# A fused four-layer attention kernel: two program blocks joined into one, and an MLP's closing products split by pair of batches

## The chip, the cores and the metric

The kernel runs on all eight cores of one Trainium2 chip. Every core holds the same weights and computes four of the 32 batches by itself; the cores exchange nothing. The metric is device time in microseconds of the slowest core. The kernel before took 234.85 us in the median of three runs (234.16 to 236.66). The profiled execution that all rows below come from took 234.6 us; its slowest core is core 6, with a span of 233.0 us from its first to its last instruction.

Engines are called as in the profile: PE (matrix products; PEld is its weight load), DVE (vector), ACT (scalar, with activation tables), POOL (GpSimd) and SP (which issues DMAs). Each has its own instruction stream. They meet only at semaphores.

## The reference

Four cross-attention layers follow each other on x (32 batches x 64 tokens x 256 features), with a context of the same shape. Only layer L1's end and layer L2's start matter for the change:

```
# end of layer L1 (its two attention parts have made x)
h = layer_norm(x) ; x = x + gelu(h @ w_fc1 + b_fc1) @ w_fc2 + b_fc2      # w_fc1: 256x1024, w_fc2: 1024x256
# start of layer L2, grouped attention: 32 query heads of 8 dims, 8 key/value heads
q = x @ Wq + bq ; k = ctx @ Wk + bk ; v = ctx @ Wv + bv
scores = q k^T * scale + mask ; attn = softmax(scores) ; out = (attn v) @ Wo + bo
x = layer_norm(out + x)
```

L0 (a convolution-like attention) and L1's two attention parts come before; L3 (attention of the latents over context and latents, then an MLP) comes after.

## The kernel before

**Tiling.** A core's four batches are two pairs of 128 tokens (PAIRS = 2, P = 128). Activations lie as 128 tokens x 256 features for each pair, or turned, as 128 features x 256 tokens. Products with L1's and the MLPs' weights are made three times in reduced-precision fp32: a value is split into a high part (a rounded copy) and a low part (the rest), and hi x hi, lo x hi and hi x lo are added up in PSUM.

**Weights.** 40 blocks of 128x1024 stream in by SP. ACT writes each block's high half (`high`, L607). POOL writes its low half by a subtraction (`low`, L320 in the first part, L1061 in the last part): one 128x1024 instruction with both inputs in SBUF. Blocks 36 to 39 (`LATE_BLOCKS`) belong to the last layer's MLP. ACT makes their high halves in the first part; POOL makes their low halves in the last part (`low(len(BLOCKS))` and so on).

**Order.** Nothing schedules at run time. Each part is a function with a `nc.Block()` in which every engine's program is written out: `phase_first` (L0, L1) walks lists of steps (`STEPS`, `SCALAR_STEPS`, `VECTOR_STEPS`, `POOL_STEPS`), `phase_last_layers` (L2, L3) is written line by line. Between the blocks all engines drain and meet at a barrier; SP then clears the first part's semaphores (`Mem.__exit__`, L109).

**The end of the first part.** `("up", 0, 0)` and `("up", 0, 1)` are h @ w_fc1: four fills of PSUM, each of which ACT turns into gelu values (L641). For each, DVE makes the high part (L828, a cast, 128x512 from SBUF to SBUF) and the low part (L830, a subtraction of two SBUF tensors) and counts up `act_ready`. `("down", 0, 0)` and `("down", 0, 1)` are the products with w_fc2 (`by_tokens`, L419). A block has four slices f; a slice and a pair have three products. PE waits for `act_ready` 1, 1, 2, 2 (block 0) and 3, 3, 4, 4 (block 1). 48 products end in one PSUM bank for both pairs, and `("add", 0, 0)` on DVE (L865) adds them to x for both.

**The start of the last part.** PE turns x (`turn_input`, L1088), opens the scores with the mask (`grouped_masks`, L1102), makes queries (`grouped_queries`, in L1082) and scores (`grouped_scores`, L1112) of pair 0, then of pair 1. For each of four units (a batch each) DVE takes the maximum (L1398) and subtracts it (L1400), both out of PSUM; ACT takes the exponent (L1323), PE turns it (L1127), and so on to the grouped context (L1143, L1148). Pair 1's masks overwrite PSUM banks 4 to 7, in which the turned input and the queries lie, so they wait for ACT's moves of the queries. POOL's program in this part begins with `one`, the residual additions (L1066) and the low halves of blocks 36 and 37 (L1061).

Of the kernel before, what the change touches and what calls it, by code (L numbers as in the profile page):

```python
# [19 lines left out]
HG = 4  # L20
# [12 lines left out]
def first_phase_steps():  # L33
# [21 lines left out]
    return s + [("up", 0, 0), ("up", 0, 1), ("down", 0, 0), ("down", 0, 1), ("add", 0, 0)]  # L55
# [39 lines left out]
class Mem:  # L95


    def __init__(self, nc, tag, psum=None):
        self.nc, self.tag, self.psum, self.stack, self.banks, self.sems = nc, tag, psum, ExitStack(), 0, []
# [5 lines left out]
    def __exit__(self, *a):  # L105
        numbers = sorted(s.num for s in self.sems)
        while numbers:
            run = [n for i, n in enumerate(numbers) if n == numbers[0] + i]
            self.nc.sync.sem_clear(range(run[0], run[-1] + 1))  # L109
            numbers = numbers[len(run):]  # L110
        return self.stack.__exit__(*a)

    def sb(self, name, shape, dt=F32):
        return self.stack.enter_context(self.nc.sbuf_tensor(f"{self.tag}_{name}", shape, dt))
# [60 lines left out]
def phase_first(nc, A, G):  # L175
    q_scale = float(K1) ** -0.5
    with Mem(nc, "first", G.psum) as m:

        w0 = m.sb("w0", [P, 4, P])
        w_vo, o_bias0 = m.sb("w_vo", [P, P]), m.sb("o_bias0", [P, 1])  # L180
        ctx_tok = m.sb("ctx_tok", [P, PAIRS, D])
        stats, mv, rstd = m.sb("stats", [P, 2 * PAIRS, 6]), m.sb("mv", [P, 2 * PAIRS, 2]), m.sb("rstd", [P, 2 * PAIRS])
        x_minus_mean, x_minus_shift = m.sb("x_minus_mean", [P, PAIRS]), m.sb("x_minus_shift", [P, PAIRS])
        normed0 = G.normed0

        (mix, prob0, prob0_t, y_sb), (ot_hi, ot_lo, act_raw) = m.pile("first_then_contexts",
            [("mix", [P, PAIRS, 2, D], F32), ("prob0", [P, PAIRS, 2, 2, D], F32), ("prob0_t", [P, 2, 2, D], F32), ("y_sb", [P, PAIRS, 2, P], F32)],
            [("ot_hi", [P, 2, HG, TOK], F32R), ("ot_lo", [P, 2, HG, TOK], F32R), ("act_raw", [P, 2, 2, TOK], F32)])
        nmax0, sum0, inv0 = m.sb("nmax0", [P, PAIRS, 2, 2]), m.sb("sum0", [P, PAIRS, 4]), m.sb("inv0", [P, PAIRS, 4])

        ctx_hi, ctx_lo = m.sb("ctx_hi", [P, KT, TOK], F32R), m.sb("ctx_lo", [P, KT, TOK], F32R)
        feat_hi, feat_lo = m.sb("feat_hi", [P, KT, TOK], F32R), m.sb("feat_lo", [P, KT, TOK], F32R)
        normed = m.sb("normed", [P, PAIRS, D])
        x_stats, x_mv, x_rstd = m.sb("x_stats", [P, PAIRS, 6]), m.sb("x_mv", [P, PAIRS, 2]), m.sb("x_rstd", [P, PAIRS])
        (v_parts,), (v_spread,) = m.pile("parts_then_spread", [("v_parts", [LAYERS * H1, 2, K1], F32)], [("v_spread", [P, H1 * K1], F32)])
        o_rows = m.sb("o_rows", [P, 3, D])

        k_sb, v_sb = shaped(G.keys_place[:, :], (P, H1, NB, KP)), shaped(G.values_place[:, :], (P, NG, PAIRS, HG * K1))
        k2_sb, own2, own4 = m.sb("k2_sb", [P, TOK]), m.sb("own2", [P, 16]), m.sb("own4", [P, 4])
        q_sb, prob, pt = m.sb("q_sb", [P, 2, HG, TOK]), m.sb("prob", [P, 2, HG, 2, T]), m.sb("pt", [P, 2, HG, 2, PAIRS, T])  # L200
# [12 lines left out]
        t_bank, o_bank = t_ps.rearrange("p h r t -> p (h r t)"), o_ps.rearrange("p r d -> p (r d)")
        weight_ps, bias_ps = s_bank[0][:, 0:P], t_bank[:, 0:1]
        mix_ps = [[bank[:, 0:D] for bank in two] for two in (c_bank, (t_bank, o_bank))]
        y_ps, o0_ps = shaped(o_bank, (P, PAIRS, 2, P)), [t_bank[:, 0:D], o_bank[:, 0:D]]
        s0_ps = [[shaped(bank, (P, 2, D)) for bank in two] for two in (s_bank, c_bank)]
        prob0_ts = [prob0_t, prob0_t1]
        f_ps, feat_ps = ([bank[:, at] for bank in (t_bank, s_bank[0])] for at in (slice(0, TOK), slice(TOK, 2 * TOK)))

        w0_in, x_in, ctx_in, ctxf_in, cols_in, rows_in = m.sem_list(
            "w0_in x_in ctx_in ctxf_in cols_in rows_in")
        ident_step, v_in, v_apart, v_kept, v_spread_in, x_opened, ctx_high, ctx_split = m.sem_list("ident_step v_in v_apart v_kept v_spread_in x_opened ctx_high ctx_split")
        half_made, eps_added, stats_done, mv_done, rstd_done, normed0_done = m.sem_list("half_made eps_added stats_done mv_done rstd_done normed0_done")
        x_means_turned, x_shifts_made = m.sem_list("x_means_turned x_shifts_made")
        w_vo_psum, w_vo_done, mix_psum, mix_act, mix_dve, s0_psum, max0_done, exp0_done, inv0_done, prob0_done = m.sem_list(
            "w_vo_psum w_vo_done mix_psum mix_act mix_dve s0_psum max0_done exp0_done inv0_done prob0_done")
        t0_psum, t0_act, t0_dve, y_psum, y_done, o0_psum, x0_done = m.sem_list("t0_psum t0_act t0_dve y_psum y_done o0_psum x0_done")
        fill_psum, rows_used = m.sem_list("fill_psum rows_used")
        fill_moved = [m.sem(f"fill_moved{n}") for n in range(2)]  # L230
        x_added, xs_done, xm_done, xr_done, xn_done, feat_psum, feat_high, feat_raw, feat_ready = m.sem_list(
            "x_added xs_done xm_done xr_done xn_done feat_psum feat_high feat_raw feat_ready")
        s_psum, max_done, shifted, exp_done, sum_done, inv_done, prob_ready = m.sem_list(
            "s_psum max_done shifted exp_done sum_done inv_done prob_ready")
        t_psum, pt_zero, pt_act, pt_dve, c_psum, ot_high, ot_ready = m.sem_list("t_psum pt_zero pt_act pt_dve c_psum ot_high ot_ready")
        act_high, act_ready = m.sem_list("act_high act_ready")
# [1391 lines left out]
```

## Time and profile before

| | |
|---|---|
| runs | 234.85 us median of 3 (234.16 to 236.66) |
| profiled execution | 234.6 us; span of its slowest core (6) 233.0 us; other cores 230.6 to 232.6 us |
| PE busy | 214.2 us, 92% of the span |
| DVE, ACT, POOL busy | 146.5 us (63%), 127.4 us (55%), 119.0 us (51%) |
| granted TensorE clock | 1.000 on core 6; 0.999 or 1.000 on every core |
| DMA | 27.82 MB; nearly nothing moves after 150 us of the span |

The shares are means over 233 us. The change concerns some 25 us of it, from 157 us to 180 us of the span; there the timelines of the engines, set beside each other, tell more than the shares. Times in the rows count from the span's start. A busy PE instruction is drawn about 0.28 us long though the next one starts 0.12 us after it, since they are pipelined.

### The profile page before, as it was taken

To read this page: it belongs to the slowest core of one execution; us is meant where nothing else is said; L and a number is where in the kernel's file an instruction comes from. 1 tells how busy PE (TensorE), PEld (TensorE's weight loads), DVE (VectorE), ACT (ScalarE), POOL (GpSimd) and SP (SyncE) were. 2 spreads that over 40 slices of the span, in tenths; PEclk is the share of its full clock that TensorE was granted. 3 is DMA by queue.
4 is the path that set the end of the run, shared out by engine and by line. 5 is a ranking of instruction groups with operands and counts; after the bars stand their busy time and mean duration, and the time that the engine had idled before them with its cause. 6 is when DMAs were issued, how large, how long until landed. Compare 5 with 4: busy or idle time off the path is not lost. (4 is left out here: it accounts for less than half of the span.)

```text
span 233.0 us, 5249 instructions; the slowest of 8 cores (230.6 to 233.0 us)
## 1 busy us (share of the span) xinstructions
PE 214.2 (92%) x2118; PEld 191.6 (82%) x2118; DVE 146.5 (63%) x299; ACT 127.4 (55%) x235; POOL 119.0 (51%) x86
## 2 busy tenths in 40 slices
PE   7689999998999999999999999799776899789994
PEld 7569887897999999889898999589655777577994
DVE  0589667416666655784668764555279786997371
ACT  2359946266957466646774465659157213652540
POOL 4263999943448367994576765760370068201100
PEclk9999999999999999999999999999999999999999
DMA  5995975279342776899355113200000000000001
GB/s 115 295 321 206 276 257 183 90 217 323 110 167 90 185 178 160 160 267 341 127 183 180 27 68 98 85 0 3 1 0 0 3 3 1 3 4 3 0 3 45
DMA packets 9883, 27.82 MB, mean 119 GB/s; under 512 B 1697, under 2 KB 3074, under 8 KB 9602
## 3 DMA queue, kind: packets, MB, share of 16 engines
q1 hardware_dynamic: 9426, 26.86, 38.6%
q10 hardware_dynamic: 432, 0.61, 1.1%
q8 instruction: 17, 0.28, 0.5%
q14 instruction: 8, 0.07, 0.1%
HBM read 27.19 MB, written 0.28 MB: 118 GB/s over the span
## 5 line engine op out<-in xcount | busy, mean ns | idle before, releaser
L320 POOL TENSOR_TENSOR g_w_lo<-g_w_raw,g_w_hi 128x1024 fp32r<-128x1024 f32 x35 | 84.0, 2420 | 43.6 <-ACT g_w_hi L607 43.6
L607 ACT ACTIVATE g_w_hi<-g_w_raw 128x1024 fp32r<-128x1024 f32 x40 | 41.5, 1064 | 3.3 <-PE psum L400 2.5
L419 PE MATMUL psum<-g_w_hi,first_ot_hi 128*128 128x256 f32 x80 | 23.4, 292 | 0.0
L419 PE MATMUL psum<-g_w_hi,first_ot_lo 128*128 128x256 f32 x80 | 22.6, 282 | 0.0
L419 PE MATMUL psum<-g_w_lo,first_ot_hi 128*128 128x256 f32 x80 | 22.5, 281 | 0.0
L852 DVE SCALAR_TENSOR_TENSOR first_ot_lo<-psum,g_cols,first_ot_hi 128x256 fp32r<-128x256 f32 x32 | 13.3, 476 | 7.7 <-ACT first_ot_hi L708 7.7
L631 ACT ACTIVATE first_q_sb<-psum,g_cols 128x256 f32<-128x256 f32 x32 | 13.2, 474 | 7.9 <-PE psum L387 7.9
L387 PE MATMUL psum<-first_feat_hi,g_w_hi 128*128 128x256 f32 x80 | 16.6, 289 | 0.0
L387 PE MATMUL psum<-first_feat_hi,g_w_lo 128*128 128x256 f32 x80 | 16.0, 281 | 0.0
L387 PE MATMUL psum<-first_feat_lo,g_w_hi 128*128 128x256 f32 x80 | 15.9, 281 | 0.0
L488 PE MATMUL psum<-first_pt,g_values_place 128*128 128x128 f32 x128 | 15.7, 276 | 0.1
L708 ACT ACTIVATE first_ot_hi<-psum,g_cols 128x256 fp32r<-128x256 f32 x32 | 13.0, 486 | 4.4 <-PE psum L488 4.3
L419 PEld LDWEIGHTS psum<-g_w_hi,first_ot_hi 128*128 128x128 f32 x80 | 15.1, 189 | 0.2
L788 DVE TENSOR_SCALAR g_keys_place<-psum,g_cols 128x128 f32<-128x128 f32 x32 | 9.0, 344 | 10.0 <-PE psum L387 10.0
L488 PEld LDWEIGHTS psum<-first_pt,g_values_place 128*128 128x128 f32 x128 | 14.9, 192 | 0.3 <-issue 0.3
L419 PEld LDWEIGHTS psum<-g_w_lo,first_ot_hi 128*128 128x128 f32 x80 | 15.1, 188 | 0.0
L419 PEld LDWEIGHTS psum<-g_w_hi,first_ot_lo 128*128 128x128 f32 x80 | 15.1, 188 | 0.0
L821 DVE TENSOR_TENSOR g_values_place<-psum,first_v_spread 128x512 f32<-128x512 f32 x16 | 11.0, 688 | 6.4 <-PE psum L400 6.1
L387 PE MATMUL psum<-first_ctx_hi,g_w_hi 128*128 128x256 f32 x64 | 13.4, 291 | 1.0 <-DVE g_w_lo L749 0.9
L691 ACT ACTIVATE psum<-psum 128x520 f32<-128x520 f32 x8 | 4.7, 588 | 16.0 <-DVE psum L836 16.0
L400 PE MATMUL psum<-g_w_hi,first_ctx_hi 128*128 128x512 f32 x32 | 13.2, 414 | 0.2 <-DVE g_values_place L821 0.2
L387 PEld LDWEIGHTS psum<-first_feat_hi,g_w_hi 128*128 128x128 f32 x80 | 12.3, 188 | 0.8 <-issue 0.4
(213 smaller groups left out, 544.7 us busy)
## 6 DMA issues: line engine op xcount, KB each, us to landing
g_w_raw<-in_stream SPq DMA_DIRECT2D x40, 512.0 KB, 5.1
first_v_spread<-v_rows SPq DMA_DIRECT2D x2, 1024.0 KB, 6.9
g_wq<-in_wq SPq DMA_DIRECT2D x2, 256.0 KB
g_wo<-in_wo SPq DMA_DIRECT2D x2, 256.0 KB
first_o_rows<-in_o_rows SPq DMA_DIRECT2D x1, 384.0 KB, 5.9
first_ctx_tok<-in_ctx_tok ACTq DMA_DIRECT2D x1, 256.0 KB, 5.9
g_x_res<-in_x_tok SPq DMA_DIRECT2D x1, 256.0 KB, 5.7
g_ctx_f<-in_ctx_f ACTq DMA_DIRECT2D x1, 256.0 KB, 8.0
```

The costliest lines, as they stand in the source:

```text
L320: pool.tensor_tensor(lo, G.w_raw[:, n % RAW_RING, :], hi.bitcast(F32), ALU.subtract).then_inc(G.low_by_pool, 1)
L387: mm = pe.matmul(fill_ps[f % 2][:, i * TOK:(i + 1) * TOK], w, x, start=(t == 0), stop=(t == 3 * KT - 1))
L400: mm = pe.matmul(fill_ps[f % 2], x, w, start=(k == 0 and t == 0), stop=(k == KT - 1 and t == 2))
L419: mm = pe.matmul(o_ps[:, p, :], x, w, start=(step[2] == 0 and first + f == 0 and p == 0 and t == 0), stop=final)
L488: mm = pe.matmul(c_ps[:, h, :, u, :], v_sb[:, g, u, h * K1:(h + 1) * K1], pt[:, n % 2, h, u, :, :].rearrange("p r t -> p (r t)"), start=Tr ...
L607: act.activation(halves(n)[0], G.w_raw[:, n % RAW_RING, :], ACT.Copy).then_inc(G.w_high, 1)
L631: last = act.activation(q_sb[:, n % 2, h, :], fill_ps[f % 2][:, i * TOK:(i + 1) * TOK], ACT.Identity, bias=col(G, "bq", a * H1 + HG * g + h))
L691: act.activation(s_two, s_two, ACT.Exp, scale=q_scale).then_inc(exp_done, 1)
L708: last = act.activation(ot_hi[:, j % 2, h, :], c_ps[:, h, :, :, :].rearrange("p r u t -> p (r u t)"), ACT.Identity, bias=col(G, "bias_v", ...
L788: last = dve.tensor_scalar(turned_batches(k_sb[:, h, :, 0:T])[:, u], fill_ps[f % 2][:, at:at + P].rearrange("p (r t) -> p r t", t=T), col( ...
L821: dve.tensor_tensor(v_sb[:, n, p, :], fill_ps[f % 2], v_spread[:, n * HG * K1:(n + 1) * HG * K1], ALU.add).then_inc(fill_moved[f % 2], 1)
L852: last = dve.scalar_tensor_tensor(ot_lo[:, j % 2, h, :], c_ps[:, h, :, :, :].rearrange("p r u t -> p (r u t)"), col(G, "bias_v", a * H1 + ...
```

## The change

1. Both parts run in one block. `phase_first` and `phase_last_layers` return five programs each, and `build` puts them end to end on every engine. The barrier between them is gone, and so is the clearing of semaphores there; both parts' semaphores are cleared at the very end. The SBUF space of the first part is given to the last part as before (`Mem.free`).
2. The MLP's second block of products goes by pair: pair 0's 12 products first. Pair 1's 12 come in two lots of six between the steps of pair 0's grouped attention. Each pair has its own PSUM bank and semaphore (`down_ps`, `down_done`).
3. The addition to x, the turning of x, and the moves of turned features and queries are done by pair as well.
4. On POOL the low halves of blocks 36 and 37 now stand directly behind the first part's program, ahead of the residual additions; `one` comes after these.

The diff, without the changed indentation and without the wrapping of functions:

```diff
-    return s + [("up", 0, 0), ("up", 0, 1), ("down", 0, 0), ("down", 0, 1), ("add", 0, 0)]
+    return s + [("up", 0, 0), ("up", 0, 1), ("down", 0, 0), ("down", 0, 1)]
...
+    down_ps = [o_ps[:, 0, :], c_bank[1][:, 0:D]]
+    down_done = [m.sem(f"down_done{p}") for p in range(PAIRS)]
...
+    def down(pe, j, f, p):
+        n = NBLOCK["down", 0, j]
+        hi, lo = (t.rearrange("p (f c) -> p f c", c=D)[:, f, :] for t in halves(n))
+        x_hi, x_lo = (t[:, j * FT // 2 + f, p * P:(p + 1) * P] for t in (act_hi, act_lo))
+        if (f, p) == (0, 0):
+            wait_block(pe, G, n)
+        pe.wait_ge(act_ready, (j * FT // 2 + f) // 2 + 1)
+        for t, (x, w) in enumerate(split_products(x_hi, x_lo, hi, lo)):
+            mm = pe.matmul(down_ps[p], x, w, start=(j == 0 and f == 0 and t == 0), stop=(j == 1 and f == FT // 2 - 1 and t == 2))
+        if j and f == FT // 2 - 1:
+            mm.then_inc(down_done[p], 1)
+        elif f == FT // 2 - 1 and p == PAIRS - 1:
+            mm.then_inc(rows_used, 1)
...
             if kind == "down":
-                by_tokens(step, *(t.rearrange("p f (r n) -> p f r n", r=PAIRS) for t in (act_hi, act_lo)), n * FT // 2, range(FT // 2))
+                pe.wait_ge(x_added, LAYERS)
+                for f in range(FT // 2):
+                    for p in range(PAIRS if n == 0 else 1):
+                        down(pe, n, f, p)
...
# phase_last_layers
-    f_ps, q2_ps = [banks[n][:, 0:TOK] for n in (4, 5)], [banks[n][:, D:D + P] for n in (6, 7, 4, 5)]
+    f_ps, q2_ps = [[banks[n][:, 0:P] for n in at] for at in ((4, 5), (6, 7))], [banks[n][:, D:D + P] for n in (4, 5, 6, 7)]
...
# POOL
-        pool.memset(one[:, :], 1.0).then_inc(one_made, 1)
-        pool.wait_ge(f_psum, KT)
-        for p in range(PAIRS):
-            pool.tensor_tensor(G.x_res[:, p, :], G.x_res[:, p, :], G.o_const2[:, :], ALU.add).then_inc(residual_made, 1)
         low(len(BLOCKS))
         low(len(BLOCKS) + 1)
+        for p in range(PAIRS):
+            pool.wait_ge(f_psum, p + 1)
+            pool.tensor_tensor(G.x_res[:, p, :], G.x_res[:, p, :], G.o_const2[:, :], ALU.add).then_inc(residual_made, 1)
+        pool.memset(one[:, :], 1.0).then_inc(one_made, 1)
...
# PE
-        turn_input()
         grouped_masks(0)
+        turn_input(0)
+        for f in range(2):
+            G.down(pe, 1, f, 1)
         grouped_queries(0)
+        for f in range(2, FT // 2):
+            G.down(pe, 1, f, 1)
         grouped_scores(0)
+        turn_input(1)
         grouped_queries(1)
         grouped_masks(1)
         grouped_scores(1)
...
# ACT
+        act.wait_ge(f_psum, 1)
+        move_features(0, 0).then_inc(f_act, 1)
+        move_query(0)
+        act.wait_ge(f_psum, 2)
+        move_features(1, 0)
+        move_features(1, 1).then_inc(f_act, 1)
+        move_query(2)
+        move_query(3)
         exponent(0)
...
# DVE
+        def add_hidden(p):
+            dve.wait_ge(G.down_done[p], 1)
+            dve.wait_ge(G.x_opened, LAYERS + 1)
+            dve.tensor_tensor(G.x_res[:, p, :], G.down_ps[p], G.x_res[:, p, :], ALU.add).then_inc(x_final, 1)
-        dve.wait_ge(f_psum, 2)
-        dve.tensor_copy(feat_f[:, 1, :], f_ps[1]).then_inc(f_dve, 1)
+        add_hidden(0)
+        dve.wait_ge(f_psum, 1)
+        dve.tensor_copy(feat_f[:, 1, 0:P], f_ps[0][1]).then_inc(f_dve, 1)
         dve.wait_ge(q_psum, 2)
         dve.tensor_scalar(q2_sb[:, 0, :, 1, :], q2_ps[1].rearrange("p (b t) -> p b t", b=2), SCORE_SCALE, G.query_cols[:, 1:2], ALU.mult, ALU.add).then_inc(q_dve, 1)
+        add_hidden(1)
...
# build
+        with Mem(nc, "first", G.psum) as first, Mem(nc, "last", G.psum) as last:
+            first_sync, first_gpsimd, first_tensor, first_scalar, first_vector = phase_first(nc, A, G, first)
+            first.free()
+            last_sync, last_gpsimd, last_tensor, last_scalar, last_vector = phase_last_layers(nc, G, layer2, layer3, out, last)
+            with nc.Block() as block:
+                @block.sync
+                def _(sp):
+                    first_sync(sp)
+                    last_sync(sp)
...
```

PE's order at the seam, before: the last of the 48 products with w_fc2 (reading `first_ot_hi` and `first_ot_lo`, the halves of the gelu values), the leave of one block and the entry of the next, then pair 0 and pair 1 of the grouped attention. `g_mask_split` is the mask, `last_feat_f` the turned x, `last_q_sb` the queries.

```order
L419 MATMUL psum<-g_w_hi,first_ot_lo 128x256
L269 UNCONDITIONAL_BRANCH
L1078 UNCONDITIONAL_BRANCH
L1088 MATMUL psum<-g_ident,g_x_res 128x128 x4
L1102 MATMUL psum<-g_mask_split,g_pick 128x512 x4
L1082 MATMUL psum<-last_feat_f,g_wq 128x128 x4
L1112 MATMUL psum<-g_values_place,last_q_sb 128x256 x8
L1082 MATMUL psum<-last_feat_f,g_wq 128x128 x4
L1102 MATMUL psum<-g_mask_split,g_pick 128x512 x4
L1112 MATMUL psum<-g_values_place,last_q_sb 128x256 x8
```

The same place on PE now: L284 are the products with w_fc2, L1115 the masks, L1100 the turning of x, L1094 the queries, L1125 the scores. Each line of dots stands for the rest of six products.

```order
L284 MATMUL psum<-g_w_hi,first_ot_lo 128x256
L1115 MATMUL psum<-g_mask_split,g_pick 128x512 x4
L1100 MATMUL psum<-g_ident,g_x_res 128x128 x2
L284 MATMUL psum<-g_w_hi,first_ot_hi 128x256
...
L1094 MATMUL psum<-last_feat_f,g_wq 128x128 x4
L284 MATMUL psum<-g_w_hi,first_ot_hi 128x256
...
L1125 MATMUL psum<-g_values_place,last_q_sb 128x256 x8
L1100 MATMUL psum<-g_ident,g_x_res 128x128 x2
L1094 MATMUL psum<-last_feat_f,g_wq 128x128 x4
L1115 MATMUL psum<-g_mask_split,g_pick 128x512 x4
L1125 MATMUL psum<-g_values_place,last_q_sb 128x256 x8
```

The masks of pair 0 moved ahead of the turning of x; the turning is done for one pair at a time; twelve products that stood ahead of the seam stand in two lots around pair 0's queries.

POOL's order at the seam, before: the last low half of the first part (L320), an addition to x (L334), the seam, `one`, the residual additions (L1066), and the low halves of blocks 36 and 37 (L1061).

```order
L320 TENSOR_TENSOR g_w_lo<-g_w_raw,g_w_hi 128x1024
L334 TENSOR_TENSOR g_x_res<-g_x_res,first_o_rows 128x512
L269 UNCONDITIONAL_BRANCH
L1032 UNCONDITIONAL_BRANCH
L1063 MEMSET last_one 1x128
L1066 TENSOR_TENSOR g_x_res<-g_x_res,g_o_const 128x256 x2
L1061 TENSOR_TENSOR g_w_lo<-g_w_raw,g_w_hi 128x1024 x2
L1037 TENSOR_SCALAR last_ln_rstd<-last_ln_mv 128x1
```

POOL now:

```order
L340 TENSOR_TENSOR g_w_lo<-g_w_raw,g_w_hi 128x1024
L354 TENSOR_TENSOR g_x_res<-g_x_res,first_o_rows 128x512
L1074 TENSOR_TENSOR g_w_lo<-g_w_raw,g_w_hi 128x1024 x2
L1080 TENSOR_TENSOR g_x_res<-g_x_res,g_o_const 128x256 x2
L1081 MEMSET last_one 1x128
L1050 TENSOR_SCALAR last_ln_rstd<-last_ln_mv 128x1
```

The two low halves (L1074) moved ahead of the residual additions, and nothing but their high halves holds them back any more.

## Rows read from the trace of the kernel before

**Rows 1.** The chain that ended last: start us, us, what.
```profile
170.47 1.24 DVE last_rmax L1398
...
178.90 1.24 DVE last_soft L1400
```

**Rows 2.** PE's timeline: start us, us, engine, line, operation, out<-in, xcount [idle before <-releaser].
```profile
159.31 0.28 PE L419 MATMUL psum<-g_w_hi,first_ot_hi 128*128 128x256 f32 x1
...
164.95 0.29 PE L419 MATMUL psum<-g_w_hi,first_ot_lo 128*128 128x256 f32 x1
166.29 0.63 PE L1088 MATMUL psum<-g_ident,g_x_res 128*128 128x128 f32 x4 [1.06 <-PEq L269]
166.68 1.17 PE L1102 MATMUL psum<-g_mask_split,g_pick 128*128 128x512 f32 x4
167.68 1.05 PE L1082 MATMUL psum<-last_feat_f,g_wq 128*128 128x128 f32 x8
169.27 1.15 PE L1112 MATMUL psum<-g_values_place,last_q_sb 32*128 32x256 f32 x16 [0.54 <-DVE last_q_sb L1460]
170.35 1.16 PE L1082 MATMUL psum<-last_feat_f,g_wq 128*128 128x128 f32 x8
...
173.09 1.15 PE L1112 MATMUL psum<-g_values_place,last_q_sb 32*128 32x256 f32 x16
```

**Rows 3.** ACT's timeline.
```profile
157.40 1.06 ACT L607 ACTIVATE g_w_hi<-g_w_raw 128x1024 fp32r<-128x1024 f32 x1
...
160.24 1.06 ACT L607 ACTIVATE g_w_hi<-g_w_raw 128x1024 fp32r<-128x1024 f32 x1
...
166.74 0.38 ACT L1352 ACTIVATE last_feat_f<-psum 128x256 f32<-128x256 f32 x1 [3.23 <-PE psum L1088]
...
171.10 0.81 ACT L1356 ACTIVATE last_q_sb<-psum,g_query_cols 128x128 f32<-128x128 f32 x2 [2.40 <-PE psum L1082]
```

**Rows 4.** DVE's timeline.
```profile
158.01 0.69 DVE L830 TENSOR_TENSOR first_ot_lo<-first_act_raw,first_ot_hi 128x512 fp32r<-128x512 f32 x1
159.22 0.43 DVE L828 CAST first_ot_hi<-first_act_raw 128x512 fp32r<-128x512 f32 x1 [0.52 <-ACT first_act_raw L641]
...
160.84 0.69 DVE L830 TENSOR_TENSOR first_ot_lo<-first_act_raw,first_ot_hi 128x512 fp32r<-128x512 f32 x1
165.27 0.69 DVE L865 TENSOR_TENSOR g_x_res<-psum,g_x_res 128x512 f32<-128x512 f32 x1 [3.73 <-PE psum L419]
...
175.26 1.21 DVE L1398 TENSOR_REDUCE last_rmax<-psum 128x16 f32<-128x1024 f32 x1
...
186.09 0.42 DVE L1419 TENSOR_TENSOR g_x_res<-psum,g_x_res 128x256 f32<-128x256 f32 x1 [0.36 <-PE psum L1082]
```

**Rows 5.** POOL's timeline at the seam.
```profile
166.25 0.19 POOL L1063 MEMSET last_one<- 1x128 f32 x1 [10.43 <-POOLq L269]
...
168.39 4.66 POOL L1061 TENSOR_TENSOR g_w_lo<-g_w_raw,g_w_hi 128x1024 fp32r<-128x1024 f32 x2
```

**Rows 6.** Core 6, DVE and POOL timelines around 102 us.
```profile
102.42 2.25 DVE L796 TENSOR_SCALAR g_keep<-g_mask_t 64x4 f32<-64x4 int32 x1
...
99.93 4.72 POOL L320 TENSOR_TENSOR g_w_lo<-g_w_raw,g_w_hi 128x1024 fp32r<-128x1024 f32 x2 [0.22 <-ACT g_w_hi L607]
```

**Rows 7.** Core 0, DVE and POOL timelines around 13 us.
```profile
12.97 0.54 DVE L777 TENSOR_TENSOR first_ctx_lo<-g_ctx_f,first_ctx_hi 128x128 fp32r<-128x128 f32 x1
13.64 1.21 DVE L749 TENSOR_TENSOR g_w_lo<-g_w_raw,g_w_hi 128x1024 fp32r<-128x1024 f32 x1
...
12.87 0.48 POOL L329 TENSOR_TENSOR first_v_parts<-first_v_parts 32x128 f32<-32x128 f32 x1 [3.56 <-DMA first_v_parts<-in_v_rows]
13.66 3.44 POOL L320 TENSOR_TENSOR g_w_lo<-g_w_raw,g_w_hi 128x1024 fp32r<-128x1024 f32 x1 [0.30 <-ACT g_w_hi L607]
```

**Rows 8.** The instructions of L109: engine, operation, count, min/median/max ns.
```profile
L109 SPq EVENT_SEMAPHORE_RANGE_CLEAR  x3: 52/108/173, 166.3 to 233.0; - x3
```

**Rows 9.** Busy time by engine in two stretches, with PEclk (the granted clock).
```profile
159.30:165.30 6.00, 5.94 (x50) 5.72 (x48) 2.19 (x5) 3.79 (x5) 0.00 (x0) 1.00 0.01 3
165.30:170.40 5.10, 3.57 (x33) 2.94 (x33) 1.44 (x3) 0.75 (x2) 3.59 (x4) 1.00 0.01 2
```

More of the change, by code:

```diff
@@ new lines, in copies_by_dve, with pair_tokens, sync, gpsimd @@
+    def copies_by_dve(unit):
+        return sum(1 for n in range(unit + 1) if n not in BY_ACT)
+    def pair_tokens(p):
+        return slice(p * P, (p + 1) * P)
+    def sync(sp):
+        for p in range(PAIRS):
+            sp.wait_ge(result_done, p + 1)
+            sp.dma_start(out[:, p, :], G.x_res[:, p, :]).then_inc(G.stored, 16)
+        sp.wait_ge(G.stored, 16 * PAIRS)
+    def gpsimd(pool):
+        def scale_ln(p):
+            r = ln_rstd[:, p:p + 1]
+            pool.wait_ge(ln_aggr, p + 1)
+            pool.tensor_scalar(r, ln_mv[:, p, 1:2], 1e-6, None, ALU.add).then_inc(ln_eps, 1)
+            pool.wait_ge(ln_eps, p + 1)
+            pool.tensor_tensor(r, r, G.minus_half[:, 0:1], ALU.pow).then_inc(ln_ready, 1)
+        def latents(p):
+            pool.wait_ge(ln_done, p + 1)
+            pool.tensor_tensor(G.x_res[:, p, :], ln_out[:, p, :], w.affine[:, 0, :], ALU.mult).then_inc(scaled, 1)
+            pool.wait_ge(scaled, 2 * p + 1)
+            pool.tensor_tensor(G.x_res[:, p, :], G.x_res[:, p, :], w.affine[:, 1, :], ALU.add).then_inc(scaled, 1)
+            pool.wait_ge(scaled, 2 * p + 2)
+            pool.tensor_tensor(attn[:, p, :], G.x_res[:, p, :], w.o_bias[:, :], ALU.add).then_inc(bias_added, 1)
+        def scale_rms(p):
+            r = rms_rstd[:, p:p + 1]
+            pool.wait_ge(rms_sum, p + 1)
+            pool.tensor_scalar(r, square_sum[:, p:p + 1], 1.0 / D, 1e-6, ALU.mult, ALU.add).then_inc(rms_eps, 1)
+            pool.wait_ge(rms_eps, p + 1)
+            pool.tensor_tensor(r, r, G.minus_half[:, 0:1], ALU.pow).then_inc(rms_ready, 1)
+        def low(n):
+            at = n % RING
+            pool.wait_ge(G.w_high, n + 1)
+            pool.tensor_tensor(G.w_lo[:, at, :], G.w_raw[:, n % RAW_RING, :], G.w_hi[:, at, :].bitcast(F32), ALU.subtract).then_inc(G.low_by_pool, 1)
+        low(len(BLOCKS))
+        low(len(BLOCKS) + 1)
+        for p in range(PAIRS):
+            pool.wait_ge(f_psum, p + 1)
+            pool.tensor_tensor(G.x_res[:, p, :], G.x_res[:, p, :], G.o_const2[:, :], ALU.add).then_inc(residual_made, 1)
+        pool.memset(one[:, :], 1.0).then_inc(one_made, 1)
+        scale_ln(0)
+        latents(0)
+        scale_ln(1)
+        latents(1)
+        low(len(BLOCKS) + 2)
+        low(len(BLOCKS) + 3)
+        for p in range(PAIRS):
+            scale_rms(p)
```

2274 lines of the change are left out of this document (1116 added, 1158 removed).

## The prediction

> **What bounds the kernel now.** I read the chain of waits first, since it says where a microsecond counts. At the seam it runs through PE, and from 170.47 us to the end of the fourth subtraction at 180.14 through DVE's maxima and subtractions, back to back [rows 1]. So the change is worth what it moves those DVE instructions: for pair 0 the first maximum at 170.47, for pair 1 the third at 175.26 [rows 1, 4]. The time goes on from the third, since the fourth unit and the rest follow it unchanged. Second I read PE's timeline for the way from the products with w_fc2 to the first maximum [rows 2]: 48 products from 159.31 to 164.95, 0.12 us each; an idle of 1.06 us, in which DVE adds (0.69 us, from 165.27 [rows 4]) and the barrier passes (165.96 to 166.29, 0.33 us); then turning, masks, queries, scores. Third come DVE and POOL, each beside the other [rows 4 to 7], because the change moves two POOL instructions.
>
> **The seam, if no engine disturbed another.** Pair 0 needs 36 of the 48 products first, so its last one starts at 159.31 + 35 x 0.12 = 163.51 and ends at 163.80. DVE's addition for a pair costs 0.42 (the same form, [rows 4]), not 0.69: done at about 164.26. That is hidden, since PE meanwhile opens the masks, 1.00 us (166.68 to 167.68 [rows 2]), from 163.63 to 164.63. Turning one pair is half of 0.39 us and a start, 0.25; the turned x reaches ACT 0.45 after the start (166.29 to 166.74 [rows 2, 3]), so at 165.08, and is moved by 165.46 (0.38 [rows 3], taken whole though the new move is half as wide; DVE's half runs beside it). PE fills this with six products, 0.72, until 165.60: nothing lost. Queries to scores took 1.59 (167.68 to 169.27, DVE's move included [rows 2]): 167.19. In that gap PE issues the queries (about 0.9) and the other six products (0.72), until 167.21. The scores then take 1.15 and hand over in 0.05 [rows 1, 2]: first maximum at **168.41, 2.06 us earlier** than 170.47. DVE's addition for pair 1 (0.42) falls into its wait ahead of this.
>
> Pair 1 gains less. PE goes on 1.08 after the scores' start (169.27 to 170.35 [rows 2]), at 168.29; the turned x reaches ACT at 168.74, and both halves are now moved by ACT, one after the other: 0.81 by the nearest row, two moves of 128x128 [rows 3]. Queries start at 169.60. From there to the end of pair 1's scores it was 3.89 (170.35 to 173.09 + 1.15 [rows 2]): 173.49, so DVE can begin at 173.54. DVE itself would be free at 168.41 + 4.79 = 173.20 (4.79 from 170.47 to 175.26). It waits 0.34, and the third maximum moves from 175.26 to 173.54: **-1.72 us**.
>
> **The end.** Clearing semaphores took 0.05, 0.11 and 0.17 us [rows 8], and two clears stood at the end. Now three do; I add 0.15 (0.05 to 0.2). So far -1.57 us.
>
> **The moved POOL instructions.** This decides it. Before, the low halves of blocks 36 and 37 came at 168.39, behind the barrier, while POOL had idled 10.43 us, from 155.82 [rows 5]. Now each starts as soon as its high half is there: ACT ends those at 158.46 and 161.30 [rows 3]. That is beside DVE's casts and subtractions of the gelu values, which run until 161.53 with POOL silent [rows 4, 5]. The trace shows what such neighbours do. At 102.42 DVE's tiny 64x4 tensor_scalar inside SBUF took 2.25 us; it ended at 104.67 as POOL's subtraction (99.93 + 4.72 = 104.65) ended [rows 6]. On core 0 a 128x128 subtraction of two SBUF tensors started beside POOL, took 0.54 and ended 0.16 after it. The other way round, POOL's subtraction started 0.02 after DVE's L749 and took 3.44, not 2.35: it ended 2.25 after DVE did [rows 5, 7]. Whoever is first is served whole. DVE's maxima out of PSUM show nothing of the kind: 1.24 beside POOL at 170.47, 1.21 without it at 175.26 [rows 1, 4, 5].
>
> No row has a 128x512 cast beside POOL; its nearest kin is the tensor_scalar, which did wait. The Trainium skill (SBUF — State Buffer, Who interferes with whom) says that DVE and GpSimd share one pair of ports under an exclusive lock, and counts casts and two-input subtractions in SBUF among the holders: by that rule, both forms wait here, and rows 6 and 7 agree with it.
>
> With it: DVE's second subtraction holds until 158.70 [rows 4]; POOL's first, asked at 158.54, ends 2.25 later, at 160.95. DVE's third cast, asked at 159.22, ends at about 161.25 (0.30 behind POOL; 0.02 to 0.43 are the ends). Its subtraction follows until 161.98. POOL's second, asked at 161.38, then runs until 164.23. DVE's fourth cast ends at 164.53, its subtraction (0.69) at 165.26. If POOL takes the turn at 161.3 instead, it is 0.18 later. PE needs this `act_ready` 4 for slice 2 of block 1, at 162.19 + 6 x 0.12 = 162.91, and the old 161.53 would have been early enough. It gets it at 165.33: a stall of **2.42 us** with everything on PE queued behind, masks and pair 1's products too, which therefore cannot fill it. The bounds of this term are 0 (no waiting) and 2.8 (each op waits whole).
>
> **Sum.** -1.72 + 0.15 + 2.42 = +0.85 us, on the profiled execution's own 234.6: **235.4 us**, forecast *no change that counts* (1% is 2.35 us, about what a measurement of this kernel tells from none). 234.6 lies 0.25 under the median of the runs. First maximum at 170.83, third at 175.96.
>
> **Rivals.**
> - *The ports are free* (these DVE forms do not wait). Then -1.57: 233.0 us. For it: no row shows a cast waiting. Against: rows 6 and 7. Chance 0.10.
> - *Only one of both forms waits.* If only casts do, the fourth subtraction ends near 164.8 instead of 165.26: 234.9. If only subtractions do, it is near 164.3: 234.5. Chance 0.08.
> - *The clock falls in the new stall*, which ends clearly slower. PE's idle of 2.4 us in front of slice 2 would be more than double the 1.06 at the seam, beside which the granted clock stayed at 1.00 [rows 2, 9]. At 1.2 GHz instead of 2.4 GHz the PE work from there to the first maximum (masks 1.00, turning 0.25, 18 products 2.16, queries 0.9, scores 1.15, together 5.5 us) would double: up to 241 us; it counts as slower once 1.5 of these 5.5 us run at the low level. The Trainium skill (TensorE: Matmul & The Clock Gate, HAM oscillation — how this bites in real kernels) describes matmul kernels whose clock falls again and again in their waits; no row of this kernel shows such a fall. Chance 0.06.
>
> The forecast has 0.76. Its own spread, from the order of turns, pair 1's moves (0.6 to 0.81), the clears and the runs' scatter of about 1 us, is 234.2 to 236.6, which takes in the second rival. **Range 234.0 to 236.6**; the free ports and the fallen clock are left out. Faster by over 1% needs the first rival and more, or luck of the runs: 0.06. Slower by over 1%: the clock, or a forecast at its upper end: 0.11. Within 1%: 0.83.
>
> **What would show it.** Right: L828's third and fourth casts about 2 and 2.5 us long beside POOL's two low halves, which stand between 158.5 and 164.3; PE idle about 2.4 us in the middle of pair 0's products; the first maximum some 0.4 later than before (counted from PE's first product with w_fc2), the third some 0.7 later. Wrong: casts of 0.43 beside POOL, the first maximum 9.1 us after that product (before: 11.16) and the total near 233; or PE rows at double spacing behind the stall.

## The result and the profile after

The changed kernel took 236.76 us in the median (235.73 to 258.31, 22 executions), the kernel before 234.41 us beside it (233.52 to 237.51): 1.0088 times as long, 95% interval 1.0069 to 1.0107. It is slower by 2.35 us, 0.16 us beyond the upper end of the range. Ratios and counts here and below leave out slow executions (a whole die at a lower clock, or a time over 1.5% above the fastest of the same kernel); medians are of all. The profiled execution took 236.17 us; its slowest core is core 2 (234.8 us).

DVE's and POOL's timelines, core 2 (start us, us, engine, line, operation, out<-in, count, [idle before <-releaser]), answering [rows 4, 5]:

```profile
157.40 0.69 DVE L846 TENSOR_TENSOR first_ot_lo<-first_act_raw,first_ot_hi 128x512 fp32r<-128x512 f32 x1
158.61 2.03 DVE L844 CAST first_ot_hi<-first_act_raw 128x512 fp32r<-128x512 f32 x1 [0.52 <-ACT first_act_raw L658]
160.68 0.69 DVE L846 TENSOR_TENSOR first_ot_lo<-first_act_raw,first_ot_hi 128x512 fp32r<-128x512 f32 x1
161.29 2.60 DVE L844 CAST first_ot_hi<-first_act_raw 128x512 fp32r<-128x512 f32 x1
163.92 0.69 DVE L846 TENSOR_TENSOR first_ot_lo<-first_act_raw,first_ot_hi 128x512 fp32r<-128x512 f32 x1
...
157.93 2.42 POOL L1074 TENSOR_TENSOR g_w_lo<-g_w_raw,g_w_hi 128x1024 fp32r<-128x1024 f32 x1 [2.69 <-ACT g_w_hi L624]
160.77 2.83 POOL L1074 TENSOR_TENSOR g_w_lo<-g_w_raw,g_w_hi 128x1024 fp32r<-128x1024 f32 x1 [0.42 <-ACT g_w_hi L624]
```

The third and fourth casts were 0.43 us before [rows 4]. The third now ends at 160.64, 0.29 behind POOL's end (157.93 + 2.42 = 160.35); the fourth at 163.89, 0.29 behind POOL's second end. POOL in its turn ends 2.26 after DVE's second subtraction (157.40 + 0.69 = 158.09) and 2.23 after the third (161.37).

PE's timeline of the same core, answering [rows 2] (first product with w_fc2: 158.71):

```profile
162.19 0.28 PE L284 MATMUL psum<-g_w_hi,first_ot_lo 128*128 128x256 f32 x1
164.67 0.39 PE L284 MATMUL psum<-g_w_hi,first_ot_hi 128*128 128x256 f32 x1 [2.21 <-DVE first_ot_lo L846]
164.89 0.28 PE L284 MATMUL psum<-g_w_lo,first_ot_hi 128*128 128x256 f32 x1
...
167.43 0.41 PE L284 MATMUL psum<-g_w_hi,first_ot_lo 128*128 128x256 f32 x1
167.64 0.41 PE L284 MATMUL psum<-g_w_hi,first_ot_hi 128*128 128x256 f32 x1
167.85 0.41 PE L284 MATMUL psum<-g_w_lo,first_ot_hi 128*128 128x256 f32 x1
168.06 0.41 PE L284 MATMUL psum<-g_w_hi,first_ot_lo 128*128 128x256 f32 x1
168.28 1.70 PE L1094 MATMUL psum<-last_feat_f,g_wq 128*128 128x128 f32 x8
```

Two things stand there. Slice 2 starts 2.48 us behind the product before it, where 0.12 would do: 2.36 us lost, in wait for the fourth subtraction. And from 167.2 us on the products are 0.21 us apart, and eight query products take 1.70 us. Busy time by engine with PEclk (the third last column), same core:

```profile
159.00:164.50 5.50, 3.46 (x29) 3.26 (x28) 5.43 (x4) 3.70 (x5) 4.18 (x2) 1.00 0.01 3
164.60:166.20 1.60, 1.53 (x10) 1.40 (x11) 0.44 (x2) 0.00 (x0) 0.00 (x0) 1.00 0.00 0
166.20:169.60 3.40, 3.40 (x17) 3.20 (x16) 0.29 (x1) 0.51 (x2) 0.73 (x1) 0.50 0.00 0
169.60:172.00 2.40, 2.40 (x27) 1.81 (x26) 0.94 (x3) 0.14 (x1) 0.00 (x0) 1.00 0.00 0
```

The granted clock fell to 0.50 (1.2 GHz) for 3.4 us, 1.5 us after PE had come out of its idle of 2.21 us; it was 1.00 over the whole seam before [rows 9]. It fell there on three of the eight cores, on cores 5 and 6 for 3.4 us too, 1.0 and 1.2 us after the idle. Their mean clock shows it, 0.992; the 0.997 of cores 3 and 4 is a fall in the last 1.5 us of the span:

```profile
core 2: 234.8 us, clock 0.992
core 3: 232.3 us, clock 0.997
core 4: 234.0 us, clock 0.997
core 5: 233.4 us, clock 0.992
core 6: 234.4 us, clock 0.992
```

Counted from PE's first product with w_fc2, the first maximum came at 11.54 to 11.57 us on the five cores without a fall (11.09 to 11.17 before) and at 13.10 to 13.13 on cores 2, 5 and 6: the fall costs 1.56 there. This is what the change did at the seam on a core with the full clock (core 0, first product at 157.08):

```profile
168.65 1.23 DVE L1424 TENSOR_REDUCE last_rmax<-psum 128x16 f32<-128x1024 f32 x1 [0.68 <-PE psum L1125]
169.91 1.22 DVE L1426 TENSOR_TENSOR last_soft<-psum,last_rmax 128x1024 f32<-128x1024 f32 x1
171.05 1.21 DVE L1424 TENSOR_REDUCE last_rmax<-psum 128x16 f32<-128x1024 f32 x1
172.30 1.23 DVE L1426 TENSOR_TENSOR last_soft<-psum,last_rmax 128x1024 f32<-128x1024 f32 x1
173.45 1.23 DVE L1424 TENSOR_REDUCE last_rmax<-psum 128x16 f32<-128x1024 f32 x1
```

First maximum at 11.57, third at 16.37, back to back: DVE doesn't wait for pair 1.

The third loss is at the end. From DVE's last instruction to the end of the span it is 2.90 to 2.98 us (2.36 to 2.50 before). Instructions of SP's sequencer there, before (core 6) and after (core 2): count, ns min/median/max, start us. COMPARE_BRANCH ends SP's wait for the output's landing, DRAIN begins the closing barrier.

```profile
L1024 SPq COMPARE_BRANCH  x1: 38/38/38, 232.4 to 232.4; - x1
L1024 SPq DRAIN  x1: 7/7/7, 232.6 to 232.6; - x1
```
```profile
L1581 SPq COMPARE_BRANCH  x1: 33/33/33, 233.6 to 233.6; - x1
L1581 SPq DRAIN  x1: 67/67/67, 234.1 to 234.1; - x1
L109 SPq EVENT_SEMAPHORE_RANGE_CLEAR  x3: 43/111/164, 234.4 to 234.7; - x3
```

The gap in front of DRAIN grew by 0.3 us, and the third clear adds 0.2 with its start.

### The profile page after: what moved, and what is told of

It is laid out like the page before. It is cut to its first block, busy times and chain, and to the rows that moved or that the text cites. A ratio compares the mean times of both kernels' runs of the same rounds, so it can differ in the third digit from the quotient of the medians.

```text
span 234.8 us, 5241 instructions; the slowest of 8 cores (231.3 to 234.8 us)
## 1 busy us (share of the span) xinstructions
PE 216.4 (92%) x2118; PEld 193.3 (82%) x2118; DVE 150.4 (64%) x300; ACT 127.6 (54%) x237; POOL 119.8 (51%) x86
## 4 chain that ended last, share of the span: by engine, by line
PE 73%; DVE 15%; issue 3%; POOL 3%; ACT 3%; DMA 2%; POOLq 0%; ACTq 0%; DVEq 0%
PE psum L406 20%; PE psum L419 9%; PE psum L433 8%; PE psum L503 6%; PE psum L1094 6%; PE psum L476 4%; DVE last_rmax L1424 3%; DVE last_soft L1426 3%; PE psum L1269 3%; PE psum L1285 2%; DMA first_ctx_tok<-in_ctx_tok 2%; DVE first_ot_hi L844 2%; PE psum L462 2%; PE psum L487 2%; POOL g_w_lo L340 1%
## 5 line engine op out<-in xcount | busy, mean ns | idle before, releaser
L433 PE MATMUL psum<-g_w_hi,first_ot_hi 128*128 128x256 f32 x64 | 18.9, 295 | 0.0
L433 PE MATMUL psum<-g_w_hi,first_ot_lo 128*128 128x256 f32 x64 | 18.0, 281 | 0.0
L433 PE MATMUL psum<-g_w_lo,first_ot_hi 128*128 128x256 f32 x64 | 18.0, 281 | 0.0
L406 PE MATMUL psum<-first_ctx_lo,g_w_hi 128*128 128x256 f32 x64 | 12.8, 281 | 0.0
L406 PE MATMUL psum<-first_ctx_hi,g_w_lo 128*128 128x256 f32 x64 | 12.7, 280 | 0.0
L419 PE MATMUL psum<-g_w_hi,first_ctx_lo 128*128 128x512 f32 x32 | 12.6, 395 | 0.0
```

Source lines behind the costliest of these rows:

```text
L406: mm = pe.matmul(fill_ps[f % 2][:, i * TOK:(i + 1) * TOK], w, x, start=(t == 0), stop=(t == 3 * KT - 1))
L419: mm = pe.matmul(fill_ps[f % 2], x, w, start=(k == 0 and t == 0), stop=(k == KT - 1 and t == 2))
L433: mm = pe.matmul(o_ps[:, p, :], x, w, start=(step[2] == 0 and f == 0 and p == 0 and t == 0), stop=(step[2] == NG - 1 and f == BLOCK // D - ...
```

## Experiments

"After w_fc2" below means: counted from PE's first product with w_fc2, on one core with the full clock; cores of a kernel differ by up to 0.1. The tail is the time from DVE's last instruction to the span's end. A core record is one core in one execution; a mean clock under 0.995 in it tells that the clock fell, not where. The one-clear and hidden-landing kernels have four executions each (three in the ratio), the others 10 to 22.

| kernel | median us | ratio to the kernel before, 95% | first / third maximum after w_fc2 | tail |
|---|---|---|---|---|
| before | 234.41 to 235.05 in four sets | 1 | 11.14 / 15.93 | 2.4 |
| changed | 236.76 | 1.0088 [1.0069, 1.0107] | 11.55 / 16.35 | 2.9 |
| late low halves | 232.72 | 0.9927 [0.9876, 0.9977] | 9.05 / 13.85 | 2.9 |
| before, early low halves | 236.13 | 1.0030 [0.9986, 1.0074] | 12.90 / 17.69 | 2.4 |
| changed, stall filled | 235.27 | 1.0011 [0.9971, 1.0051] | 11.57 / 16.36 | 2.9 |
| one early low half | 233.71 | 0.9925 [0.9880, 0.9970] | 9.36 / 14.15 | 2.9 |
| late, products ahead | 233.88 | 0.9975 [0.9963, 0.9988] | 10.35 / 15.15 | 2.9 |
| late, early memsets | 232.76 | 0.9931 [0.9895, 0.9968] | 9.05 / 13.85 | 2.9 |
| late, one clear | 232.73 | 0.9913 [0.9883, 0.9942] | 9.05 / 13.85 | 2.8 |
| the same, landing hidden | 231.69 | 0.9873 [0.9848, 0.9899] | 9.05 / 13.85 | 2.0 |
| the same, three products behind | 234.54 | 0.9936 [0.9897, 0.9975] | 9.80 / 14.87 | 2.0 |

### The two low halves back behind the residual additions

```diff
-        low(len(BLOCKS))
-        low(len(BLOCKS) + 1)
         for p in range(PAIRS):
             ...
         pool.memset(one[:, :], 1.0).then_inc(one_made, 1)
+        low(len(BLOCKS))
+        low(len(BLOCKS) + 1)
```

> POOL makes the low halves of blocks 36 and 37 behind the residual additions again; everything else as in the changed kernel. Port theory (the two early low halves hold DVE's third and fourth casts, hence the PE stall, hence the fallen clock): L844's four casts 0.43 us each, no PE idle in front of slice 2 of block 1, granted clock 1.0 on every core; first maximum 9.2 us after PE's first product with w_fc2 (11.55 less the 2.36 of stall), third 14.0 (before: 15.95); the tail stays 0.5 longer than before. Time 234.4 - 1.95 + 0.5 = 232.9 us. Rival (the stall comes from the products by pair or from the joined programs): casts or stall stay, first maximum 11.5 after that product, some 236 us.

Measured: 232.72 us. DVE's timeline, core 0:

```profile
158.04 0.43 DVE L844 CAST first_ot_hi<-first_act_raw 128x512 fp32r<-128x512 f32 x1 [0.52 <-ACT first_act_raw L658]
158.50 0.69 DVE L846 TENSOR_TENSOR first_ot_lo<-first_act_raw,first_ot_hi 128x512 fp32r<-128x512 f32 x1
159.20 0.43 DVE L844 CAST first_ot_hi<-first_act_raw 128x512 fp32r<-128x512 f32 x1
...
167.17 1.23 DVE L1424 TENSOR_REDUCE last_rmax<-psum 128x16 f32<-128x1024 f32 x1 [0.68 <-PE psum L1125]
```

All casts take 0.43 on all cores, PE doesn't wait in front of slice 2, and no clock falls at the seam. (It was expected at 1.0 throughout; on cores 1 and 2 of the profiled execution it fell near the kernel's start, see the last section.) The first maximum stands 2.50 earlier than in the changed kernel. So the move of two POOL instructions made the whole loss; all the rest of the change is worth 2.1 us less at the third maximum and 0.5 more at the end. Products by pair and the joined programs cause no stall.

### The kernel before with early low halves alone

```diff
# end of POOL's program in the first part
+                for n in (len(BLOCKS), len(BLOCKS) + 1):
+                    hi, lo = halves(n)
+                    pool.wait_ge(G.w_high, n + 1)
+                    pool.tensor_tensor(lo, G.w_raw[:, n % RAW_RING, :], hi.bitcast(F32), ALU.subtract).then_inc(G.low_by_pool, 1)
# and taken out of POOL's program in the last part
```

> The kernel before, with its barrier, its products for both pairs together and its old order; only the low halves of blocks 36 and 37 stand at the end of POOL's first part. Port theory: third and fourth casts 2.0 and 2.6 us, PE idle some 2.2 us in front of slice 2 of block 1, first maximum 11.1 + 2.4 = 13.5 us after PE's first product with w_fc2, and on cores whose clock falls behind that idle up to 1.6 more: 236.8 us without a fall, 238.4 with one on the slowest core. Rival (the moved low halves alone do nothing): 234.4 us and 11.1.

Measured: casts 2.01 to 2.03 and 2.60 to 2.62 us, as expected; first maximum at 12.9 after w_fc2 (1.75 later, not 2.4). PE's timeline, core 4:

```profile
164.23 0.39 PE L423 MATMUL psum<-g_w_hi,first_ot_hi 128*128 128x256 f32 x1 [1.50 <-DVE first_ot_lo L834]
...
166.98 0.63 PE L1090 MATMUL psum<-g_ident,g_x_res 128*128 128x128 f32 x4 [1.06 <-PEq L269]
```

I had overlooked the product order: with both pairs together, slices 0 and 1 of block 1 are 12 products, not 6, so slice 2 is due 0.72 later and the same delay leaves 0.72 less of a stall. No clock fell at this idle of 1.50 in the profiled execution, and 2 of 80 core records have a mean clock under 0.995, no more than for the kernel before beside it (11 of 232). The interval of its ratio takes in 1, so its total shows nothing by itself. The rows show that the early low halves delay the seam without any other part of the change.

### The stall filled with products

```diff
                 for f in range(FT // 2):
+                    if (n, f) == (1, 2):
+                        for _ in range(18):
+                            pe.matmul(s_bank[1][:, 0:D], act_hi[:, 0, 0:P], G.w_hi[:, NBLOCK["down", 0, 1] % RING, 0:D], start=True, stop=True)
                     for p in range(PAIRS if n == 0 else 1):
```

> The changed kernel with 18 more PE products of slice 0's shape (0.12 us each, 2.16 us) into an unused PSUM bank, in front of slice 2 of block 1; their sums are read by nobody. Clock theory (the fall to 0.5 follows from PE's idle): stall still there (slice 2 starts 2.5 us late, casts 2.0 and 2.6), but PE idles under 0.4 us, granted clock 1.0 on every core, first maximum 11.55 on all cores, 236.8 - 1.56 = 235.2 us. Rival (the fall has another cause, such as the joined programs or the order of the other work): cores 2, 5, 6 or others still fall to 0.5 for some 3.4 us, first maximum 13.1 there, 236.8 us.

Measured: 235.27 us. PE's timeline, core 2:

```profile
161.92 2.29 PE L592 MATMUL psum<-g_w_hi,first_ot_hi 128*128 128x256 f32 x18
164.31 0.39 PE L284 MATMUL psum<-g_w_hi,first_ot_hi 128*128 128x256 f32 x1
164.53 0.28 PE L284 MATMUL psum<-g_w_lo,first_ot_hi 128*128 128x256 f32 x1
```

Slice 2 is as late as in the changed kernel (2.5 us behind the product before), but no core's clock falls at the seam and the first maximum is at 11.55 to 11.58 on all eight. Of 64 core records 1 has a mean clock under 0.995, against 93 of 160 of the changed kernel. The fall follows from PE's idle, and is worth 236.76 - 235.27 = 1.5 us of the total (the medians come from two sets; by the ratios, each to the kernel before beside it, it is 0.8%, 1.8 us).

### Only one of the two early

> Only block 36's low half stands early on POOL, block 37's behind the residual additions. Port theory by turns: third cast 2.0 us, fourth 0.43; the fourth subtraction ends some 3.8 us after PE's first product with w_fc2, where slice 2 wants it at 3.6: PE stalls 0.2 to 0.3 us, no clock falls, first maximum 9.45, some 233.1 us. Rival (each early low half costs its half of the stall): 1.2 us of stall, first maximum 10.4, 234.1 us.

The edit leaves `low(len(BLOCKS))` where the change put it and has `low(len(BLOCKS) + 1)` behind `one`. Measured: third cast 2.02, fourth 0.42, and slice 2 starts 0.31 behind the product before it, so 0.19 late; first maximum 9.36; 233.71 us. PE, core 0:

```profile
161.71 0.28 PE L284 MATMUL psum<-g_w_hi,first_ot_lo 128*128 128x256 f32 x1
162.02 0.38 PE L284 MATMUL psum<-g_w_hi,first_ot_hi 128*128 128x256 f32 x1
```

The cost isn't shared evenly between the two moves. Before, the fourth subtraction ended at 161.53 [rows 4], 2.22 after w_fc2, and slice 2 is due at 3.60: a slack of 1.4 us takes up nearly all of the first delay of 1.6, and the second finds none left: 0.19 and the second cast's 2.60 - 0.43 make the whole stall of 2.36.

### Pair 1's products directly behind pair 0's

```diff
-        grouped_masks(0)
-        turn_input(0)
-        for f in range(2):
-            G.down(pe, 1, f, 1)
-        grouped_queries(0)
-        for f in range(2, FT // 2):
-            G.down(pe, 1, f, 1)
+        for f in range(FT // 2):
+            G.down(pe, 1, f, 1)
+        grouped_masks(0)
+        turn_input(0)
+        grouped_queries(0)
         grouped_scores(0)
```

> As the run with late low halves (232.7 us, first maximum 9.05 us after PE's first product with w_fc2), but pair 1's twelve products stand directly behind pair 0's, ahead of the masks. Theory (placing them between the steps of pair 0 fills PE's waits for the moved features and queries): all 48 products end at 5.7 instead of 4.26 + fillers, then masks 0.94, turn, 0.75 of waiting for the features, queries 0.8, 0.45 of waiting, scores 1.15: first maximum 10.0, PE idle 0.5 and 0.4 in front of queries and scores, 233.7 us. Rival (the order of these twelve products is worth nothing, the gain is the barrier's alone): first maximum 9.1, 232.7 us.

Measured: first maximum 10.35, third 15.15, 233.88 us. PE's timeline, core 2:

```profile
166.89 1.13 PE L1094 MATMUL psum<-last_feat_f,g_wq 128*128 128x128 f32 x8 [0.47 <-DVE last_feat_f L1488]
168.55 1.15 PE L1125 MATMUL psum<-g_values_place,last_q_sb 32*128 32x256 f32 x16 [0.54 <-DVE last_q_sb L1490]
```

The two idles are those that the twelve products fill otherwise. So of the 2.1 us that the third maximum gains with late low halves, the order of the products gives 1.3; the other 0.8 belong to the missing barrier, the masks ahead and the work by pair, which were not separated. (My 10.0 was too early: the queries' start to the scores' is 1.66, which I had put at 1.25.)

### Memsets in place of the early low halves

```diff
+        for n in (len(BLOCKS), len(BLOCKS) + 1):
+            pool.wait_ge(G.w_high, n + 1)
+            pool.memset(G.w_lo[:, n % RING, :].bitcast(F32), 0.0).then_inc(G.blank, 1)
# and both low halves behind `one`, after a wait for both memsets
```

> As the run with late low halves, but where the changed kernel had the two early low halves POOL now writes zeros to the same two places (memset, 128x1024, no input), and the real low halves come late. Theory A (a cast of DVE from SBUF to SBUF waits for whatever POOL does with SBUF): third and fourth casts are stretched to the end of the memset beside them. Theory B (only reading counts): casts 0.43 us, first maximum 9.05, 232.7 us. By A the stretch is the rest of a memset, which no row prices at this size; PE stalls only if both together delay DVE's fourth subtraction past 3.6 us behind PE's first product with w_fc2.

Measured: third cast 0.53 us on every core, fourth 0.42 (it is over before the second memset). DVE and POOL, core 0:

```profile
159.69 0.69 DVE L846 TENSOR_TENSOR first_ot_lo<-first_act_raw,first_ot_hi 128x512 fp32r<-128x512 f32 x1
160.90 0.53 DVE L844 CAST first_ot_hi<-first_act_raw 128x512 fp32r<-128x512 f32 x1 [0.52 <-ACT first_act_raw L658]
...
160.20 0.96 POOL L1078 MEMSET g_w_lo<- 128x1024 f32 x1 [2.70 <-ACT g_w_hi L624]
163.03 0.96 POOL L1078 MEMSET g_w_lo<- 128x1024 f32 x1 [1.88 <-ACT g_w_hi L624]
```

The cast ends 0.27 behind the memset (161.16), as it ended 0.29 behind the subtractions: a cast waits even for a POOL instruction that reads nothing (theory A). The subtraction with two inputs, which ran until 160.38, did not hold the memset up: 0.96 beside it, 0.96 alone. With 0.1 us of delay nothing reaches PE.

### The end: one clear, and the landing hidden

```diff
# first.sems = last.sems = m.sems: one list, cleared by one instruction
# and in the second kernel also
-        sp.wait_ge(G.stored, 16 * PAIRS)          # in last_sync, inside the block
+            nc.sync.wait_ge(G.stored, 16 * PAIRS) # behind the block, ahead of the clear
```

> As the run with late low halves, but all semaphores are cleared by one instruction at the end instead of three. Theory (of the 0.52 us by which the end after DVE's last instruction grew, some 0.2 are the third clear, the other 0.3 stand in front of SP's DRAIN and are not the clears'): from DVE's last instruction to the span's end 2.7 us instead of 2.91; SP's DRAIN still 2.2 behind DVE's last end. 232.5 us. Rival (one long clear costs as much as three): 2.9 us, 232.7.

> As the one-clear run, but SP waits for the landing of the output behind the block's closing barrier instead of ahead of it, so the barrier runs while the output is under way. Theory (the DRAIN and the barrier, 0.7 us behind the landing, are hidden by the 1.4 us of landing): the clear follows the landing at 1.8 us behind DVE's last end; tail 2.1 us; 231.9 us. Rival (the gap in front of DRAIN follows any end of SP's program, or the barrier takes longer than the landing): tail 2.6 us or more, 232.5.

The one clear (core 0):

```profile
L109 SPq EVENT_SEMAPHORE_RANGE_CLEAR  x1: 261/261/261, 230.3 to 230.3; - x1
```

One instruction takes 0.26 us where the three took 0.11, 0.16 and 0.04 and two starts: the tail goes from 2.91 to 2.76 to 2.82, about 0.12, less than the 0.2 expected, and 232.73 us shows nothing of it. With the wait behind the block the tail is 2.01 to 2.08 and the time 231.69. SP's waits in that kernel (us in total, times, longest):

```profile
SPq L109 <- DMA out<-g_x_res: 0.7, 1, 0.7
```

Barrier and DRAIN now run while the output is under way, and what is left of the landing when they are done is 0.7 us. This kernel is 1.3% faster than the kernel before and the fastest of all by its median; its interval overlaps that of the run with late low halves, and what sets the two apart is read from the tail.

### Three of pair 1's products behind pair 0's scores

```diff
-        for f in range(2, FT // 2):
-            G.down(pe, 1, f, 1)
+        G.down(pe, 1, 2, 1)
         grouped_scores(0)
+        G.down(pe, 1, 3, 1)
```

> As the run with the landing hidden (late low halves, one clear, SP's wait for the landing behind the barrier; 231.7 us), and the last three of pair 1's twelve products stand behind pair 0's scores. Theory (PE is busy without a gap from the first product to the scores, 9.05 us to the first maximum, so 0.35 us of products taken out of it bring the scores forward until the moved queries are the last to arrive): scores and first maximum 0.17 to 0.2 earlier, at 8.87; pair 1's scores still come before DVE is free, so the third maximum keeps its 4.79 behind the first; 231.5 us. Rival (pair 1's scores come too late then): third maximum 5.0 or more behind the first, 231.7 or more.

Measured: first maximum 9.80, 0.75 later instead of 0.18 earlier; 234.54 us. DVE's timeline, core 1:

```profile
168.35 0.42 DVE L1485 TENSOR_TENSOR g_x_res<-psum,g_x_res 128x256 f32<-128x256 f32 x1 [1.88 <-PE psum L284]
168.69 1.21 DVE L1423 TENSOR_REDUCE last_rmax<-psum 128x16 f32<-128x1024 f32 x1
```

Both theories had missed the wait on DVE: `add_hidden(1)` stands ahead of the first maximum there and needs all twelve products. Three products moved past the scores on PE hold up the maximum that the scores were hurried for. The third maximum comes 5.07 behind the first, as the rival had it. Its PE also idles more: 15 of 64 core records have a mean clock under 0.995, and in the profiled execution the clock fell on cores 0 and 7 at 174.95 and 177.36 us, well behind the seam, which no other profiled execution here shows.

## Why the prediction was wrong, point by point

- **The direction was right, the size short by 1.5 us.** Forecast +0.85, measured +2.35 between the medians, which is 1.0% (0.88% by the ratio), at the line of 1% that I had drawn between no change and slower.
- **The moved POOL instructions: sized right.** Casts of about 2 and 2.5 forecast, 2.03 and 2.60 measured; a stall of 2.42 forecast, 2.36 measured; first maximum 11.52 forecast, 11.55 measured on cores with the full clock. Removing the cause removed it. The rule of the Trainium skill (SBUF — State Buffer, Who interferes with whom) that casts in a two-port mode take the pair of ports that POOL uses, and a two-input subtraction stands only in the way of POOL's reads, agrees with the trace of the memsets too: cast stretched from 0.43 to 0.53, memset beside the subtraction 0.96 as alone. This settles the first two rivals: free ports would have left casts of 0.43, and if only one form waited, the forecast's ends give a stall of 1.5 to 2.0, not 2.36.
- **The seam without disturbance: first maximum right, third mis-sized.** Forecast 9.10 after w_fc2 and 14.23; the run with late low halves has 9.05 and 13.85. The term that failed is pair 1's wait of 0.34: I priced ACT's two moves of turned features by two query moves (0.81 [rows 3]). ACT's timeline after, core 2, has 0.45, and the seam was worth 2.1, not 1.72:

```profile
172.18 0.45 ACT L1369 ACTIVATE last_feat_f<-psum 128x128 f32<-128x128 f32 x2 [2.44 <-PE psum L1100]
```

- **The end: mis-sized.** 0.15 forecast, 0.5 measured. The third clear was 0.2; the other 0.3, in front of SP's DRAIN, I had not thought of. It came with the joined block, as the kernels with a barrier don't have it; why SP needs it was not tried.
- **The rival of the falling clock: this is the step that failed.** The sum put it at nothing and the rivals gave it a chance of 0.06. It came on 3 of 8 cores of the profiled execution, and 93 of 160 core records have a mean clock under 0.995. The kernel's time is that of its slowest core, and in each of the 20 executions counted at least one core has such a record: the 0.06 would have had to be near 1. I took an idle of 1.06 us without a fall [rows 2, 9] as evidence for one more than twice as long. As to the price: 3.4 us at half clock cost 1.56, close to half of it, far from the upper end of 5.5. The Trainium skill (TensorE: Matmul & The Clock Gate, HAM oscillation — how this bites in real kernels) describes clocks that fall in the waits of matmul kernels; the trace agrees that such a fall follows a wait, though here it began 1.0 to 1.5 us after PE had started again. That the idle is the cause is shown by the stall filled with products.
- **Sum.** The third maximum came 0.42 later (16.35 against 15.93: the stall less the seam's gain), the end grew by 0.5, the fall on the slowest core cost 1.56: about +2.5 against +2.35 measured. The filled stall, in which only the clock's term is missing, took 235.27, near the forecast of 235.4. That nearness is partly luck, since the third maximum was 0.3 better than forecast and the end 0.35 worse.

Open: which cores fall. In the profiled execution cores 2, 5 and 6 did, with idles as long as the others' (2.21 against 2.19 on core 0).

## What to carry to other kernels

An instruction moved earlier on an idle engine is not free: look at what the neighbour that shares its ports does in that stretch, and put it where DVE works out of PSUM (in the run with late low halves a maximum on core 0 took 1.22 us beside them and 1.22 without); here two such moves turned a gain of 0.7% into a loss of 0.9%. Price a new PE idle twice, once as time and once as a fall of the clock behind it; and when the slowest of eight cores counts, a chance of one half per core becomes nearly a certainty for the kernel. Ahead of moving work past a step on one engine, look for the waits in program order that it makes on the others (the last experiment), and let the closing barrier run while the output lands: some 0.75 us of the tail for one moved wait.

## What the hardware showed that was not expected

- A PE idle of 2.2 us was followed by a fall to 0.50 of the granted clock, beginning 1.0 to 1.5 us after PE had started again and lasting 3.4 us, on 3 of 8 cores of the profiled execution; 58% of the core records have a mean clock under 0.995, against 5% in a set of the kernel before. Behind the idle of 1.50 of the barrier kernel falls were no more frequent than in the kernel before; whether its length alone makes the difference was not tried.
- Such falls also come near the kernel's start, now and then and in kernels with and without the barrier: on core 1 of the run with late low halves it fell from 18.3 to 21.7 us, behind an idle of 2.78 us that ended at 16.98 with DVE's low half, and on core 2 from 16.3 us on. These cores are 233.9 and 233.5 us long beside 229.9 to 230.8 of the six others. A part of the scatter between executions is of this kind.
- A cast waits for a memset of POOL (0.53 against 0.43 us), though that reads nothing.
- One clear of all semaphores takes 0.26 us, not much less than three that clear the same (0.32 together).
